# Gate batches and attention groups woven together at the handover; list and table work placed in later attention steps

**Profile.** How to read it: one execution, slowest core, us unless ns; L and a number is a source line. 1 busy time by engine, 2 the same in 40 slices (tenths; PEclk the granted TensorE clock), 3 DMA queues, 4 the chain that set the end, 5 groups by cost and what they waited for, 6 DMA issues and landing times. The chain is left out here.

```text
span 418.5 us, 9948 instructions
## 1 busy us (share of the span) xinstructions
PE 365.0 (87%) x2697; PEld 329.7 (79%) x2697; DVE 308.4 (74%) x1324; ACT 285.0 (68%) x729; POOL 232.4 (56%) x409
## 2 busy tenths in 40 slices
PE   1699999558959999999999799989999999999990
PEld 0689896247838887888877789989999999999990
DVE  3379974689857898888888826667877878777782
ACT  3676762357937989999999837766666666666660
POOL 4756864187777777801000000007888888888884
PEclk9955656869996999999999989999999999999996
DMA  5990000001222222101101312223444445554432
GB/s 150 278 264 22 2 1 2 0 33 52 73 75 78 71 78 76 59 27 37 39 26 39 90 52 60 66 52 46 66 66 67 64 66 69 68 73 65 52 34 25
DMA packets 48789, 26.85 MB, mean 64 GB/s; under 512 B 7136, under 2 KB 47584, under 8 KB 48736
## 3 DMA queue, kind: packets, MB, share of 16 engines
q1 hardware_dynamic: 37472, 17.73, 15.9%
q0 software_dynamic: 11264, 8.50, 14.4%
HBM read 13.52 MB, written 12.68 MB: 63 GB/s over the span
## 5 line engine op out<-in xcount | busy, mean ns | idle before, releaser
L540 POOL DMA_INDIRECT out<-y,xg x64 | 101.4, 1584 | 18.6 <-POOL idle L539 18.6
L849 ACT ACTIVATE hid<-ps,u 128x128 f32<-128x128 f32 x256 | 73.0, 368 | 46.8 <-PE ps L704 46.8
L729 PE MATMUL ps<-w,hid 128*128 (+1 forms) x620 | 85.2, 277 | 2.2 <-ACT hid L849 1.9
L729 PEld LDWEIGHTS ps<-w,hid 128*128 128x128 f32 x620 | 76.5, 192 | 3.7 <-issue 2.9
L526 POOL DMA_INDIRECT sorted_rows<-rows,slot x64 | 66.9, 1045 | 19.5 <-issue 18.9
L704 PE MATMUL ps<-xgT,u 128*128 128x128 f32 x512 | 69.0, 278 | 5.6 <-DVE u L1109 5.5
L704 PEld LDWEIGHTS ps<-xgT,u 128*128 128x128 f32 x512 | 62.1, 191 | 7.8 <-ACT xgT L839 7.2
L1140 DVE TENSOR_TENSOR z<-ps,b2rep 128x128 f32<-128x128 f32 x155 | 39.0, 285 | 36.8 <-PE ps L729 31.5
L539 POOL MEMSET idle<- 128x1 f32 x64 | 29.2, 456 | 51.4 <-DVE y L1163 51.4
L1037 DVE TENSOR_TENSOR u<-ps,bsb 128x512 f32<-128x512 f32 x64 | 39.7, 683 | 10.3 <-PE ps L592 6.4
L1109 DVE COPY u<-w 128x258 f32 x128 | 42.9, 335 | 0.1
(11 more groups left out here) (188 smaller groups left out, 808.0 us busy)
## 6 DMA issues: line engine op xcount, KB each, us to landing
xg<-sorted_rows SPq DMA_DIRECT2D x91, 65.5 KB, 2.0
x<-in_L_attn_mu SPq DMA_DIRECT2D x16, 256.0 KB, 5.3
out<-x SPq DMA_DIRECT2D x16, 256.0 KB, 2.4
w<-in_L_ffn_W SPq DMA_DIRECT2D x1, 1024.0 KB, 7.1
w<-in_L_ffn_W SPq DMA_DIRECT2D x2, 512.0 KB, 7.3
sorted_rows<-rows,slot POOLq DMA_INDIRECT x64, 2.4
out<-y,xg POOLq DMA_INDIRECT x64, 3.3
b2rep<-in_L_ffn_b SPq DMA_DIRECT2D x1, 512.0 KB, 5.5
```

The source lines that it names most:

```text
L540: pool.indirect_dma_start(out_rows, bass.IndirectOffsetOnAxis(ap=xg[:, n % XB, TOK:TOK + 1].bitcast(U32), axis=0), y[:, m % YB, :], None, ...
L729: last = pe.matmul(psY[n % 2][:, i * D:(i + 1) * D], hid[:, n % 2, i * HC + c, :], w, start=(c == 0), stop=(c == HC - 1))
L849: last = nc.scalar.activation(hid[:, n % 2, m, :], psH[n % 2][:, m * P:(m + 1) * P], ACT.Relu, bias=bias)
```

**Timings so far.**

| | before |
|---|---|
| median of 3 runs | 421.11 us (420.11 to 421.74) |
| profiled execution | 420.3 us |
| its span in the trace | 418.5 us |
| granted TensorE clock, mean | 0.911 |
| busy: PE / DVE / ACT / POOL | 365.0 / 308.4 / 285.0 / 232.4 us |
| attention, first to last SiLU | 73.8 to 232.7 us |
| scatter to the sorted list | 86.4 to 171.6 us (starts of first and last of 64) |
| first transpose of the walk | 246.66 us |

**Reference program.**

```python
xn = _layernorm(x, axis=-1)
x = x + _L0_attn_ref(xn, ...) + _L0_ffn_ref(xn, ...)

# attention: WINDOW = 4, TOPK = 8
h = jax.nn.silu(h @ Wm1 + bm1) @ Wm2 + bm2        # self and 4 neighbours before it
local_msgs = h.mean(axis=2)
scores = jnp.where(causal_mask[None], -jnp.inf, q @ k / sqrt(D))
topk_v, topk_i = jax.lax.top_k(scores, TOPK)       # softmax over the 8 best only
glob = jnp.einsum('bnm,bmd->bnd', attn, v)
return jnp.concatenate([local_msgs, glob], axis=-1) @ Wo + bo

# feed-forward: 8 experts, the best 2 of the gate's softmax for each token
top_vals, top_idx = jax.lax.top_k(softmax(input @ Wg), 2)
out = sum over experts of (relu(x @ W1[e] + b1[e]) @ W2[e] + b2[e]) * score[e]
```

**Modification.** In front of the attention, the last gate batches and groups 0 and 1 are now written out by hand in one sequence on each engine. The functions `attend(a)` are cut into named pieces with the same instructions (on TensorE `projections`, `attended`, `scores`, `values`, `turn_weights`, `local`; on VectorE `best_scores`, `messages`, `chosen_weights`, `results`, `pair_sums`; on ScalarE `chosen_sums`, `query`, `log_sums`, `neighbours`, `exponentials`, `messages`, `values`, `turned_weights`). On VectorE the list starts and first slots go from before the score search of group 0 to the end of step 2, the second slots to the end of step 3, the table to the end of step 4. The product that spreads the table goes from step 4 to 6, its reading from the head of step 4 to behind the messages of step 6, the second table to the end of step 16, the bias sum (`expert_biases`) from step 6 to 8. On GpSimd the scatter now comes before the 28 small copies of `after`. The new order, cut to its core (in order: constants, GpSimd, TensorE, ScalarE, VectorE):

```diff
-        A0 = NB + 1
-        LAST = NG + 3
+        TABLE_STEP = 6
...
-            for t in range(NB + 3):
-                if batch(t) and t >= 2:
+            for t in range(NB):
+                if t >= 2:
                     normal(t)
                 if t == 1:
                     pool.iota(rows[:, :, TOK:TOK + 1].bitcast(U32), [[P, NT], [0, 1]], base=0,
@@ -503,6 +502,21 @@
                     gates(t - 3)
                 if batch(t - 2):
                     choose(t - 2)
+            gates(NB - 3)
+            choose(NB - 2)
+            gates(NB - 2)
+            choose(NB - 1)
+            gates(NB - 1)
+
+            pool.wait_ge(gate_ready, NB)
+            pool.wait_ge(tok_ready, 1)
+            pool.wait_ge(xn_ready, 2 * NB)
+            for c in range(2):
+                pool.wait_ge(slot_ready, c + 1)
+                link(pool.memset(idle[:, :], 0.0))
+                for j in range(c * HALF, (c + 1) * HALF):
+                    pool.indirect_dma_start(sorted_rows, bass.IndirectOffsetOnAxis(ap=slot[:, j:j + 1], axis=0),
+                                            rows[:, j, :], None).then_inc(sent, 16)
...
+            def tables():
+                pe.wait_ge(diag_ready, 1)
+                pe.wait_ge(pT_ready, TABLE_STEP - 1)
+                pe.matmul(psT[0][:, 0:4 * NT], ones[:, :], diag[:, :, :].rearrange("p n t -> p (n t)"),
+                          start=True, stop=True).then_inc(table_psum, 1)
...
+                if g == TABLE_STEP - 1:
+                    pe.wait_ge(table_ready, 1)
...
+            for t in range(NB):
                 if batch(t - 3):
                     ranks(t - 3)
                 if batch(t - 1):
                     logits(t - 1)
-                if batch(t):
...
-                if t >= A0:
-                    if t == A0:
-                        pe.wait_ge(walk_const_ready, 1)
-                        pe.wait_ge(mload, 16 * N_MLOAD)
-                    attend(t - A0)
-            for a in range(NB + 3 - A0, LAST):
-                attend(a)
+            ranks(NB - 3)
+            logits(NB - 1)
+            pe.wait_ge(walk_const_ready, 1)
+            pe.wait_ge(mload, 16 * N_MLOAD)
+            pe.wait_ge(xT_ready, 2 * NB)
+            projections(0)
+            ranks(NB - 2)
+            scores(0)
+            values(0)
+            projections(1)
+            ranks(NB - 1)
+            scores(1)
+            values(1)
+            turn_weights(0)
+            local(0)
+            for a in range(2, NG + 2):
+                if live(a):
+                    projections(a)
+                if a == TABLE_STEP:
+                    tables()
+                attended(a - 2)
+                if live(a):
+                    scores(a)
+                    values(a)
+                if live(a - 1):
+                    turn_weights(a - 1)
+                    local(a - 1)
...
+            query(0)
+            neighbours(0)
+            signed(NB - 2)
+            messages(0)
+            signed(NB - 1)
+            values(0)
+            for a in range(1, NG + 1):
+                chosen_sums(a - 1)
+                if live(a):
+                    query(a)
+                log_sums(a - 1)
+                if live(a):
+                    neighbours(a)
+                exponentials(a - 1)
+                if live(a):
+                    messages(a)
+                    values(a)
+                turned_weights(a - 1)
...
+            slots(NB - 4)
+            onehot(NB - 3)
+            best(NB - 2)
+            places(NB - 3)
+            messages(0)
+            slots(NB - 3)
+            best(NB - 1)
+            onehot(NB - 2)
+            places(NB - 2)
+            pair_sums(0)
+            best_scores(0)
+            slots(NB - 2)
+            onehot(NB - 1)
+            messages(1)
+            places(NB - 1)
+            chosen_weights(0)
+            pair_sums(1)
+            slots(NB - 1)
+            for a in range(2, NG + 2):
+                if live(a - 1):
+                    best_scores(a - 1)
+                if live(a):
+                    messages(a)
+                if a == TABLE_STEP:
+                    tables_read()
+                if live(a - 1):
+                    chosen_weights(a - 1)
+                results(a - 2)
+                if live(a):
+                    pair_sums(a)
+                if a == 2:
                     list_starts()
                     list_slots(0)
-                if t >= A0:
-                    attend(t - A0)
-                if t == NB + 2:
+                if a == 3:
                     list_slots(1)
+                if a == 4:
                     table()
-            for a in range(NB + 3 - A0, LAST + 1):
-                if a == 4:
-                    tables_read()
+                if a == 8:
+                    expert_biases()
+                if a == NG:
                     extra_table()
-                attend(a)
-                if a == 6:
-                    dve.wait_ge(eload, 16 * N_ELOAD)
-                    dve.wait_ge(mload, 16 * N_MLOAD)
-                    dve.wait_ge(setup_done, 1)
-                    dve.tensor_tensor(bsum[:, :], bsum[:, :], borep[:, :], ALU.add).then_inc(bsum_ready, 1)
-                    dve.wait_ge(bsum_ready, 1)
-                    dve.tensor_tensor(b2rep[:, :, :], b2rep[:, :, :], bsum[:, :].unsqueeze(1).to_broadcast([P, E, D]),
```

More of the change, by code:

```diff
@@ L517, in _ @@
             last.then_inc(after_ready, 1)
[L519 to L527, removed]
             for g in range(NG):
@@ L582, in ranks @@
                 last.then_inc(rank_psum, 1)
[L584 to L592, removed]
-                if a == 4:
[L594 to L626, removed]
-                    for j in range(TG):
[L628 to L650, removed]
@@ L652, in _, with projections @@
-            for t in range(NB + 3):
+            def projections(g):
+                wait(pe, v_ready, g)
+                pe.matmul(psQV[:, :], wqk[:, :], xTg(g), start=True, stop=True).then_inc(q_psum, 1)
+                wait(pe, b_ready, g)
+                pe.matmul(psB[:, :], wm1[:, 1, :], xTg(g), start=True, stop=True).then_inc(b_psum, 1)
+                wait(pe, u_ready, g)
+                pe.matmul(psA[:, :], wm1[:, 0, :], xTg(g), start=True, stop=True).then_inc(a_psum, 1)
+            def tables():
[3 more added lines that the diff above has]
+                          start=True, stop=True).then_inc(table_psum, 1)
@@ new lines, in attended @@
+            def attended(g):
+                pe.wait_ge(pT_ready, g + 1)
+                pe.wait_ge(v_ready, g + 1)
+                for h in range(GB):
+                    o = psLO[:, 2 * h * P:(2 * h + 1) * P]
+                    pe.matmul(o, pT[:, h, 0:P], v[:, g % 3, 2 * h, :], start=False, stop=True, skip_group_check=True)
+                    o = psLO[:, (2 * h + 1) * P:(2 * h + 2) * P]
+                    pe.matmul(o, pT[:, h, P:2 * P], v[:, g % 3, 2 * h, :], start=False, stop=False,
+                              skip_group_check=True)
+                    last = pe.matmul(o, pT[:, h, 2 * P:3 * P], v[:, g % 3, 2 * h + 1, :], start=False, stop=True,
+                                     skip_group_check=True)
+                last.then_inc(o_psum, 1)
@@ new lines, in scores @@
+            def scores(g):
+                pe.wait_ge(q_ready, g + 1)
+                if g == 0:
+                    pe.wait_ge(gate_read, NB)
+                wait(pe, e_ready, g)
+                for h in range(GB):
+                    k0, k1 = (xT[:, g * TG + 2 * h + k, :] for k in range(2))
+                    q0, q1 = (q[:, g % 2, (2 * h + k) * P:(2 * h + k + 1) * P] for k in range(2))
+                    pe.matmul(psS[h][:, 0:P], q0, k0, start=True, stop=False)
+                    pe.matmul(psS[h][:, 0:P], identb[:, :], future[:, :], start=False, stop=True)
+                    pe.matmul(psS[h][:, P:2 * P], q1, k0, start=True, stop=True)
+                    pe.matmul(psS[h][:, 2 * P:3 * P], q1, k1, start=True, stop=False)
+                    last = pe.matmul(psS[h][:, 2 * P:3 * P], identb[:, :], future[:, :], start=False, stop=True)
+                last.then_inc(s_psum, 1)
@@ new lines, in values, with turn_weights @@
+            def values(g):
+                for j in range(TG):
+                    last = pe.matmul(psQV[:, j * P:(j + 1) * P], xT[:, g * TG + j, :], wvo[:, :],
+                                     start=True, stop=True)
+                last.then_inc(v_psum, 1)
+            def turn_weights(g):
+                pe.wait_ge(pr_ready, g + 1)
+                if g == 0:
+                    pe.wait_ge(place_ready, 2 * NB)
+                wait(pe, pT_ready, g)
+                if g == TABLE_STEP - 1:
+                    pe.wait_ge(table_ready, 1)
+                for h in range(GB):
+                    for k in range(SW):
+                        last = pe.transpose(psT[h][:, k * P:(k + 1) * P], pr[:, h, k * P:(k + 1) * P], ident[:, :])
```

(191 more changed lines are left out.)

63 lines of the change are left out of this document (removed).

**Predicted.** It took one loop of waits among VectorE, ScalarE and TensorE, one turn per attention group, as the bound. The sum 421.1 - 8 + 1.5 gave 414.6 us; the forecast was 415.0, range 410.5 to 419.8.

**After the run.** Faster: a run takes 1.4% less time than it did.

The changed kernel took 414.97 us (median of 4 runs, 413.32 to 416.98), the kernel before 420.62 us on the same chip (420.11 to 421.74). The ratio is 0.9862, with a 95% interval of 0.9834 to 0.9889: 5.6 us less. Its profiled execution took 414.36 us, with a span of 412.5 us where the one before had 418.5, and a mean granted TensorE clock of 0.917 beside 0.911.

A forecast was written before the change was run, and what follows sets the result against it.

The forecast's parts named there:

- the loop's gain: Attention loop after the gate: expected 7 to 9 us earlier with all counted, entered as 8 in the sum.
- The term for the table read: Step 4 of the loop: reading the tables behind the messages of step 6 should hide the wait, about 5 us gained.
- the second term: Handover from gate to groups 0 and 1: gate batches in VectorE's idle time and an earlier SiLU 1, 4 to 6 us more.
- The term for the late second table: Attention's end: the walk's first fetch waits for the table, landing up to 1 us behind the first transpose; 1.5 us added.
- The case of a slower kernel: Mutual waits in the handover while the later table holds up the walk's prefetch: 4 us lost against 2 gained, 423.5; slower 0.07.
- The scatter's later end: GpSimd's scatter before the walk: claimed to end some 10 us later, near 185, still ahead of the walk.
- The feared mutual waits in the handover: Handover from gate to attention: interleaved order might make VectorE and TensorE wait for each other, part of 4 us lost.

**Why the prediction was right in its total and wrong in its terms.**

The forecast was 415.0 us and the measurement 414.97. Its direction and the loop's gain (7 to 9 us forecast, 8.4 in the trace) held. The split behind that gain did not: the table reads were worth more than forecast, the interleaving and the moved list nothing, and the late second table cost more. That these errors cancelled almost to nothing is luck.

**The main cause.** The kernel became faster because VectorE no longer reads the first tables, and no longer makes the second one, ahead of the score search of step 4. The kernel before with nothing but this table work moved, the first tables read in step 6 and the second table behind step 16, took 414.82 us, beside 420.51 for the kernel before and 414.97 for the full change. The other way round, the changed kernel with the first tables read in step 4 again took 419.41 us: this one read carries about 4 us of it. The runs do not take the second table out of step 4 alone. VectorE takes its work in order, so a wait of 3.87 us for a product that TensorE made only after its projections held up the score search behind it, and TensorE, ScalarE and VectorE all wait for each other once per turn. The Trainium skill, "TensorE: Matmul & The Clock Gate", section "Architectural detail: the array is 16× 32×32, not 1× 128×128", calls VectorE's queue a strict FIFO; the trace agrees: in the kernel before, the search starts at 121.83, right behind the tables, though TensorE had ended its scores at 113.2.

**The term for the table read (about 5 us) was too small.** Moving the first tables and the second one, and nothing else, shortened turn 4 (from one SiLU to the next) from 14.99 to 9.19 us and turn 5 from 11.99 to 9.18, 8.6 us together. The forecast counted the wait of 3.87 us and the second table of 2.0, which are turn 4's 5.8, and read TensorE's idle time of 5.43 us as a sign of them, not as a cause of more. Behind it TensorE ran at half clock: granted 0.50 between 126 and 130 us, 1.00 in the same window once the reads were moved. The Trainium skill, on the same page in section "What's actually happening", has TensorE throttled to 1.2 GHz after idle time and back to 2.4 GHz after activity; the trace agrees, with 0.76 us for two products behind the idle time and 0.46 in the turns without it. That this half clock is what turn 5 lost is the reading of the traces; no run changed the clock alone. With the read put back and the second table left late, the wait was 2.46 us, TensorE stood idle 3.69 us, and the clock from 126 to 130 us was again low, 0.58.

**The failed step is the second term, that "gate batches in VectorE's idle time of groups 0 and 1, and a SiLU 1 no longer behind the first half of the list, should gain 4 to 6 us more".** Weaving gate batches into the first two groups and spreading the list over steps 2 to 4 gained nothing that the times show once the table reads were moved: 414.97 us with both, 415.16 with the list spread but the handover not woven, 414.82 with neither. The intervals of the three reach 1 to 3 us to each side, but the traces agree: from the last copy of the gate to the last SiLU it took 163.9, 163.0 and 163.7 us. Only with the first tables still read in step 4 did the two gain something, 1 to 2 us of time. The second and third SiLU did come earlier, but by as much without the weaving, since the list had left turns 1 and 2. Turns 3, 4 and 5 then took 13.03, 11.71 and 10.84 us instead of the 9.2 to 9.3 of undisturbed turns, some 8 us back for the 8.1 that had been won up to the third SiLU. The weaving brought the first SiLU from 13.4 to 11.1 us after the last copy of the gate (12.1 and 12.3 in two more kernels with the woven handover), but turn 1 grew from 12.1 us (list spread, not woven) to 14.1, as the gate work then stood in that turn. The forecast had seen that the list was only moved, had put about 1 us to spare per step against it, and still booked the earlier SiLU as a gain. Of the 8.5 us of list and table work the three turns paid 8.0, so the spare time was hardly there. And behind the first half of the list TensorE stood idle 3.89 us and then ran at half clock, as it had behind the table reads.

**The term for the late second table (1.5 us, of which up to 1 for the late first transpose) was too small: 2.9 us.** The table is ready at 235.1, and the first fetch goes out 2.3 us later and lands 2.1 us after that, so that TensorE waits 2.6 us instead of up to 1. The Trainium skill, "DMA: Bandwidth & Descriptors", section "Anatomy of one DMA — SWDGE (gpsimd) path", gives about 2.0 us of fixed cost to a transfer on GpSimd's path. These fetches are issued by SP, so no run here tests that figure; they took 2.0 us in the median. The forecast measured against the attention's end in the old trace, where TensorE ran that end at the lower clock (its last transposes took 1.54 us, 0.87 after the change); at full clock it arrived earlier and waited longer. The changed kernel's first products of the walk ran at 1.2 GHz in turn, 1.14 us for four instead of 0.71. With the second table behind step 14 this stretch took as long as before the change, 44.92 us from the last SiLU to the first unit of two experts, though the lower clock then fell into the attention's end.

**A sum that does not come out.** The case of a slower kernel was put at 423.5 us from 4 us lost and 2 gained; from 421.1 these terms give 423.1.

**What held.** The scatter's later end did no harm, though it was 20 us later and not the forecast 10: its last transfer starts at 192.1 us instead of 171.6, still 45 us ahead of the first fetch, which waited for VectorE's second table alone. The walk from its first unit of two experts on took 140.4 us instead of 141.0. The feared mutual waits in the handover did not outweigh the gain: TensorE does wait 5.2 us for VectorE's one-hot, up to 74.2, and turn 1 is 2 us longer than without the weaving, but the first SiLU had come 2.3 us earlier.

**What to carry to other kernels.**

In a software-pipelined loop over several engines, look first for an instruction at the head of a step whose producer stands late in the same step of another engine: here the loop paid its wait in full (5.8 us with the work behind it) and 2.8 us more in the next turn, in which TensorE ran at half clock behind its idle time, and moving the read behind work that was ready gave both back. Work that no one needs yet cost about the same in whichever turn of this loop it stood, as its engine was nearly full in all of them (about 8 us), so moving it makes early marks look better without making the end earlier; take it out of the loop's engine, or put it where that engine waits anyway. To know what a rewritten schedule is worth, undo its parts one by one: here the table work moved alone took 414.8 us, the whole change 415.0.

**What the runs showed that was not expected.**

- The late second table cost about the same by two different roads. In the changed kernel TensorE waited 2.61 us for the first fetch, and its lower clock fell on the walk's first units. With only the table reads moved the lower clock fell in the attention's end (0.81 from 230 to 236 us), so that TensorE came later, waited 0.87 us and kept its full clock in the walk (1.00 from 240 to 246 us), but VectorE had one stop of 3.39 us at 251.3, where the kernel before, the changed one and the one with the second table behind step 14 have one of 1.85 to 1.87. From the last SiLU to the first unit of two experts it came to 47.8 and 47.6 us (44.8 before). The line in its timeline:

```profile
247.94 8.37 SPq L383 DMA_DIRECT2D xg<-sorted_rows  x11
...
251.32 0.29 DVE L1141 TENSOR_TENSOR z<-ps,b2rep 128x128 f32<-128x128 f32 x1 [3.39 <-issue]
```

  What VectorE waited for is not shown ("issue"). The kernel with the list spread but not woven and the one with the first tables read in step 4 again have a long stop too, of 3.01 us. In all three the transfers were crowded just then, the last stores and a dozen fetches together (DMA share 0.78 from 246 to 252 us with only the table reads moved, 0.19 before); in the changed kernel the share was as high (0.80) and the stop stayed at 1.87 us. So the crowding alone does not explain it, and the cause stays open.
- The same code reached its first SiLU 11.1, 12.1 and 12.3 us after the last copy of the gate in three kernels that are alike up to there. The three projections in front of it took 2.05, 1.56 and 1.02 us in the quickest case and 2.06, 1.91 and 1.91 in the slowest: the moment at which TensorE's clock came back decided it. A change of that size between single traces of the handover says nothing about the code.
- The same idle time did not always cost the clock. With the list spread but not woven TensorE stood idle 3.91 us in front of the scores of step 3, as in the changed kernel (3.89), but its first two products behind it took 0.46 us instead of 0.77, and the granted clock from 107 to 111 us was 0.75 there and 0.50 in the changed kernel. Turn 4 was 11.16 us with the one and 11.71 with the other, so most of the lower clock was hidden there behind VectorE's list work.
